# Accumulating the expert rows of a mixture-of-experts block into the output with one scatter after another

### What does this kernel compute?

```python
def ffn(x, router_w, expert_bias, gate_proj, up_proj, down_proj):
    logits = einsum('bsh,eh->bse', x, router_w) + expert_bias
    scores = softmax(logits, axis=-1)
    top_w, top_idx = top_k(scores, 4)
    top_w = top_w / sum(top_w, axis=-1, keepdims=True)
    g = einsum('bsh,khe->bske', x, gate_proj)      # 256 -> 224, per expert
    u = einsum('bsh,khe->bske', x, up_proj)
    out = einsum('bske,keh->bskh', silu(g) * u, down_proj)
    sel = take_along_axis(out, top_idx[..., None], axis=2)
    return sum(sel * top_w[..., None], axis=2)
# x: (1, 1024, 256) after attention; gb: a gate per column
h = layernorm(x) * (1 + cb) + sb
x = x + gb * ffn(h, ...)
```

### What was edited?

The router weights are stored as four more columns of xn_rows, so that each gathered row has them. VectorE picks the one weight that the row's choice names (hot_j has a 1 at it) and multiplies the hidden activations with it. The residual x_sb is stored to the output before the expert loop, and the scatters add their rows into the output (compute_op=ALU.add). Rows of two tiles can be of the same token, so each scatter waits for the one before. z_rows, its reading back and the sums at the end are gone. VectorE's loop over the tiles is unrolled.

```diff
-        xn_rows = dram("xn_rows", [T, E], F32)
-        z_rows = dram("z_rows", [TOPK * T, E], F32)
+        xn_rows = dram("xn_rows", [T, E + TOPK], F32)
...
         # SyncE
-            for s in range(4):
-                sp.wait_ge(scattered[s], 16 * len(range(s, MAX_TILES, 4)))
-            for t in range(NT):
-                sp.dma_start(z_sb[t], z_rows.rearrange("(j t p) e -> p t j e", p=P, j=TOPK)[:, t]).then_inc(z_in[t], 16)
-            for t in range(NT):
-                if t in SUM_DVE:
-                    sp.wait_ge(acc_done, SUM_DVE.index(t) + 1)
-                else:
-                    sp.wait_ge(acc_pool, SUM_POOL.index(t) + 1)
-                sp.dma_start(out[P * t:P * t + P, :], x_sb[:, t, :]).then_inc(out_stored, 16)
-            sp.wait_ge(out_stored, 16 * NT)
+            sp.wait_ge(x2_done, NT)
+            sp.dma_start(out.rearrange("(t p) e -> p t e", p=P), x_sb[:]).then_inc(out_stored, 16)
+            sp.wait_ge(w_top_done, 1)
+            sp.dma_start(xn_rows.rearrange("(t p) e -> p t e", p=P)[:, :, E:E + TOPK], top_w).then_inc(xn_stored, 16)
+            sp.wait_ge(scattered, 16 * MAX_TILES)
...
         # ScalarE
-            act.wait_ge(w_top_done, 1)
-            for t in SUM_POOL:
-                act.wait_ge(z_in[t], 16)
-                for j in range(TOPK):
-                    act.activation(z_sb[t][:, j, :], z_sb[t][:, j, :], ACT.Identity,
-                                   scale=top_w[:, t, j:j + 1]).then_inc(z_scaled, 1)
...
         # GpSimd
-            pool.wait_ge(tab_done, 1)
-            pool.wait_ge(xn_stored, 32)
+            pool.wait_ge(tab_done, 2)
+            pool.wait_ge(xn_stored, 48)
 
             def gather(n):
 
                 if n >= 4:
                     pool.wait_ge(xgT_ready, n - 3)
+                    pool.wait_ge(row_w_done, n - 3)
...
             def scatter(n):
 
                 pool.wait_ge(y_evac, n + 1)
-                pool.indirect_dma_start(z_rows, bass.IndirectOffsetOnAxis(ap=tab_i[:, n, 1:2].bitcast(U32), axis=0),
-                                        y_sb[:, n % 4, :], None, bounds_check=TOPK * T - 1,
-                                        oob_is_err=False).then_inc(scattered[n % 4], 16)
+                if n == 0:
+                    pool.wait_ge(out_stored, 16)
+                else:
+                    pool.wait_ge(scattered, 16 * n)
+                pool.indirect_dma_start(out, bass.IndirectOffsetOnAxis(ap=tab_i[:, n, 1:2].bitcast(U32), axis=0),
+                                        y_sb[:, n % 4, :], None, bounds_check=T - 1,
+                                        oob_is_err=False, compute_op=ALU.add).then_inc(scattered, 16)
...
-            for n, t in enumerate(SUM_POOL):
-                for j in range(TOPK):
-                    pool.wait_ge(z_scaled, TOPK * n + j + 1)
-                    ins = pool.tensor_tensor(x_sb[:, t, :], x_sb[:, t, :], z_sb[t][:, j, :], ALU.add)
-                    if j < TOPK - 1:
-                        link(ins)
-                ins.then_inc(acc_pool, 1)
...
         # VectorE
+            dve.tensor_scalar(tab_i[:, :, 1], tab_j, TOPK * T + T - 1, None, ALU.bitwise_and).then_inc(tab_done, 1)
+            link(dve.tensor_scalar(tab_j, tab_j, 10, TOPK - 1, ALU.logical_shift_right, ALU.bitwise_and))
+            link(dve.tensor_copy(tab_f, tab_j))
+            link(dve.tensor_tensor(hot_j, tab_f.unsqueeze(2).broadcast_to([P, NTAB, TOPK]),
+                                   c_experts[:, 0:TOPK].unsqueeze(1).broadcast_to([P, NTAB, TOPK]), ALU.is_equal))
+
+            def weigh(n):
+
+                dve.wait_ge(gathered[n % 4], 16 * (n // 4) + 16)
+                dve.tensor_tensor_reduce(picked[:, n % 4], xg[:, n % 4, E:], hot_j[:, n, :], 1.0, 0.0, ALU.mult, ALU.add,
+                                         row_w[:, n % 4:n % 4 + 1]).then_inc(row_w_done, 1)
...
-                    dve.tensor_tensor(hid[:, c % 2, :], silu[:, c % 2, :], ps[:, 2 + c % 2, INTER:2 * INTER],
-                                      ALU.mult).then_inc(hid_done, 1)
+                    dve.wait_ge(row_w_done, n + 1)
+                    dve.scalar_tensor_tensor(out=hid[:, n % 2, :], in0=silu[:, n % 2, :], scalar=row_w[:, n % 4:n % 4 + 1],
+                                             in1=ps[:, 2 + n % 2, INTER:2 * INTER], op0=ALU.mult,
+                                             op1=ALU.mult).then_inc(hid_done, 1)
...
                     if n - 2 >= 4:
-                        dve.wait_ge(scattered[s], (i + (c - 2) // 4) * 16)
+                        dve.wait_ge(scattered, (n - 5) * 16)
...
-            for t in SUM_DVE:
-                dve.wait_ge(z_in[t], 16)
-                for j in range(TOPK):
-                    ins = dve.scalar_tensor_tensor(out=x_sb[:, t, :], in0=z_sb[t][:, j, :], scalar=top_w[:, t, j:j + 1],
-                                                   in1=x_sb[:, t, :], op0=ALU.mult, op1=ALU.add)
-                    if j < TOPK - 1:
-                        link(ins)
-                ins.then_inc(acc_done, 1)
```

More of the change, by code:

```diff
@@ L53 @@
 OWN_DVE = (1, 3, 5, 7)
-SUM_DVE = (0, 1, 3, 4, 6, 7)
-SUM_POOL = (2, 5)
 MAX_TILES = (T * TOPK + NX * (P - 1)) // P
@@ L233, in adaln_block @@
         tab_i = late([P, NTAB, 2], I32)
+        hot_j = late([P, NTAB, TOPK])
+        tab_j = late([P, NTAB], I32)
         ended = late([NTAB, NX])
@@ L238, in adaln_block @@
         late = carver(probs[:].rearrange("p s n -> p (s n)"))
-        xg = late([P, 4, E])
+        xg = late([P, 4, E + TOPK])
+        row_w = late([P, 4])
+        picked = late([P, 4, TOPK])
         xT = late([P, 2, KE, P])
@@ L248, in adaln_block @@
         hot_hi = late([P, 2, tab_n, NTAB], BF16)
[L250 to L254, removed]
         ps = ctx.enter_context(nc.psum_tensor("ps", [P, 8, CH], F32))
@@ L368, in adaln_block @@
         y_evac = sem("y_evac")
[L369 to L373, removed]
+        scattered = sem("scattered")
+        row_w_done = sem("row_w_done")
         out_stored = sem("out_stored")
@@ L523, in _ @@
                 sp.wait_ge(xn_done[hf], TC)
-                sp.dma_start(xn_rows.rearrange("(t p) e -> p t e", p=P)[:, TC * hf:TC * hf + TC, :],
+                sp.dma_start(xn_rows.rearrange("(t p) e -> p t e", p=P)[:, TC * hf:TC * hf + TC, 0:E],
                              xn[:, TC * hf:TC * hf + TC, :]).then_inc(xn_stored, 16)
-            for s in range(4):
-                sp.wait_ge(scattered[s], 16 * len(range(s, MAX_TILES, 4)))
-            for t in range(NT):
-                sp.dma_start(z_sb[t], z_rows.rearrange("(j t p) e -> p t j e", p=P, j=TOPK)[:, t]).then_inc(z_in[t], 16)
-            for t in range(NT):
-                if t in SUM_DVE:
-                    sp.wait_ge(acc_done, SUM_DVE.index(t) + 1)
-                else:
-                    sp.wait_ge(acc_pool, SUM_POOL.index(t) + 1)
-                sp.dma_start(out[P * t:P * t + P, :], x_sb[:, t, :]).then_inc(out_stored, 16)
-            sp.wait_ge(out_stored, 16 * NT)
+            sp.wait_ge(x2_done, NT)
[3 more added lines that the diff above has]
+            sp.wait_ge(scattered, 16 * MAX_TILES)
         @block.scalar
@@ L1160, in _ @@
                                           op0=ALU.mult, op1=ALU.add))
[L1161 to L1170, removed]
-                                      ALU.mult, ALU.add).then_inc(xT_dve, 1)
[L1172 to L1175, removed]
-                    dve.tensor_tensor(hid[:, c % 2, :], silu[:, c % 2, :], ps[:, 2 + c % 2, INTER:2 * INTER],
-                                      ALU.mult).then_inc(hid_done, 1)
[L1178 to L1181, removed]
-                        dve.wait_ge(scattered[s], (i + (c - 2) // 4) * 16)
-                    dve.tensor_tensor(y_sb[:, s, :], ps[:, 6 + c % 2, 0:E], gates[:, 1, :], ALU.mult).then_inc(y_evac, 1)
@@ L1185, in _ @@
-            tiles(dve, tile, -1, MAX_TILES + 2)
-            for t in SUM_DVE:
-                dve.wait_ge(z_in[t], 16)
-                for j in range(TOPK):
-                    ins = dve.scalar_tensor_tensor(out=x_sb[:, t, :], in0=z_sb[t][:, j, :], scalar=top_w[:, t, j:j + 1],
-                                                   in1=x_sb[:, t, :], op0=ALU.mult, op1=ALU.add)
-                    if j < TOPK - 1:
-                        link(ins)
-                ins.then_inc(acc_done, 1)
+            link(dve.scalar_tensor_tensor(out=tab_j, in0=tab_f, scalar=-1.0, in1=tab_e, op0=ALU.add, op1=ALU.add))
@@ new lines, in _ @@
+            dve.tensor_scalar(tab_i[:, :, 0], tab_j, T - 1, None, ALU.bitwise_and).then_inc(tab_done, 1)
+            dve.tensor_scalar(tab_i[:, :, 1], tab_j, TOPK * T + T - 1, None, ALU.bitwise_and).then_inc(tab_done, 1)
[3 more added lines that the diff above has]
+                                   c_experts[:, 0:TOPK].unsqueeze(1).broadcast_to([P, NTAB, TOPK]), ALU.is_equal))
@@ new lines, in weigh, with tile @@
+            def weigh(n):
+                dve.wait_ge(gathered[n % 4], 16 * (n // 4) + 16)
```

(26 more changed lines are left out.)

### What does the profiler show before the change?

The page is one execution under the profiler, slowest core; times in us unless marked ns, Lnnn a source line. Parts: engine busy times, 40 slices in busy tenths (PEclk is TensorE's granted clock), DMA queues, the critical chain, the costliest instruction groups (busy, mean ns, idle before and its releaser), DMA issues.

```text
span 543.5 us, 9250 instructions
## 1 busy us (share of the span) xinstructions
PE 455.1 (84%) x2167; PEld 234.4 (43%) x2168; DVE 323.1 (59%) x1035; ACT 256.0 (47%) x407; POOL 227.5 (42%) x257
## 2 busy tenths in 40 slices
PE   3997769999999999999998886479998999799800
PEld 1773213343334334334333466236554656465500
DVE  3742997888898888888782165914332333243336
ACT  2264616676766667667657743023232333233211
POOL 5575792333333322233313000056665666465422
PEclk9597958999999999999999985579998999899965
DMA  8627445233332233222213011022222222133074
GB/s 196 246 59 237 166 181 202 98 102 104 104 97 76 82 102 102 92 88 92 87 53 102 1 39 40 0 68 69 73 68 66 70 69 76 55 84 67 0 245 141
DMA packets 29407, 53.02 MB, mean 98 GB/s; under 512 B 5144, under 2 KB 14030, under 8 KB 29383
## 3 DMA queue, kind: packets, MB, share of 16 engines
q1 hardware_dynamic: 20119, 30.35, 16.8%
q0 software_dynamic: 8720, 21.87, 13.9%
q10 hardware_dynamic: 544, 0.53, 0.3%
HBM read 38.47 MB, written 16.22 MB: 101 GB/s over the span
## 4 chain that ended last, share of the span: by engine, by line
PE 67%; DVE 11%; issue 8%; DMA 7%; another core or an unknown queue 2%; ACT 2%; SPq 1%; DVEq 0%; POOL 0%; ACTq 0%; POOLq 0%
PE ps L1489 13%; PE ps L1335 12%; PE ps L1371 11%; PE ps L1348 9%; PE ps L1499 7%; PE ps L1394 3%; DVE junk L986 3%; PE ps L1480 3%; PE ps L1230 2%; DMA w_dn<-in_Wq 2%; PE ps L1473 2%; DVE x_sb L1191 2%; DMA k_st<-z_rows 1%; PE ps L1434 1%
## 5 line engine op out<-in xcount | busy, mean ns | idle before, releaser
L986 DVE CUSTOM_DVE_ANT_0 junk<-ps,bias_t 128x512 bf16<-128x512 f32 x256 | 172.5, 686 | 50.8 <-PE ps L1335 48.7
L634 ACT ACTIVATE probs<-ps 128x1024 f32<-128x1024 f32 x128 | 130.4, 1025 | 81.2 <-PE ps L1357 36.6
L1335 PE MATMUL ps<-k_st,q_st 96*128 96x512 bf16 x256 | 103.5, 407 | 18.9 <-DVE mx L986 11.7
L1489 PE MATMUL ps<-w_gu,probs 128*128 x188 | 83.7, 569 | 0.0
L872 POOL DMA_INDIRECT probs<-xn_rows,bias_t x47 | 48.1, 1023 | 76.4 <-DVE bias_t L1162 62.1
L1348 PE MATMUL ps<-q_st,k_st 123*128 123x512 bf16 x256 | 78.4, 388 | 1.7 <-DMA q_st<-m_rows 1.6
L1335 PEld LDWEIGHTS ps<-k_st,q_st 96*128 96x128 bf16 x256 | 26.2, 102 | 105.8 <-DVE mx L986 87.4
L879 POOL DMA_INDIRECT z_rows<-probs,bias_t x47 | 48.1, 1023 | 52.9 <-DVE probs L1183 39.0
L1371 PE MATMUL ps<-probs,v_st 128*32 128x512 f32 x512 | 69.0, 611 | 0.6 <-ACT probs L634 0.6
L1176 DVE TENSOR_TENSOR probs<-probs,ps 128x224 f32<-128x224 f32 x47 | 18.2, 387 | 84.6 <-ACT probs L710 59.2
L766 POOL COPY v_st<-v_all 128x128 f32 (+1 forms) x16 | 4.6, 292 | 130.7 <-PE ps L1371 130.6
(11 more groups left out here) (193 smaller groups left out, 582.5 us busy)
## 6 DMA issues: line engine op xcount, KB each, us to landing
k_st<-k_rows SPq DMA_DIRECT2D x32, 192.0 KB
w_gu<-in_gate_proj POOLq DMA_DIRECT2D x16, 224.0 KB, 3.0
w_gu<-in_up_proj POOLq DMA_DIRECT2D x16, 224.0 KB, 3.3
w_dn<-in_down_proj POOLq DMA_DIRECT2D x16, 224.0 KB, 3.3
q_st<-q_rows SPq DMA_DIRECT2D x16, 192.0 KB
k_st<-z_rows SPq DMA_DIRECT2D x4, 512.0 KB, 5.9
al_rows<-w_gu SPq DMA_DIRECT2D x1, 1536.0 KB, 10.1
k_st<-al_rows SPq DMA_DIRECT2D x32, 48.0 KB
```

The costliest lines, as they stand in the source:

```text
L634: act.activation(probs[:, j % 4, :], ps_st[j % 2].rearrange("p b n -> p (b n)"), ACT.Exp).then_inc(exp_done, 1)
L986: dve.tensor_tensor_reduce(junk[:, half, :], ps_max[half], bias_t[:, g % 2, off:off + CH], 1.0, -3.0e38, ALU.add, ALU.max, mx[:, g % 2, q, ...
L1335: pe.matmul(ps_max[half], q_st[0:R_QK, s, q * P:q * P + P], k_st[0:R_QK, 0, s, CH * half:CH * half + CH], start=True, stop=True).then_inc( ...
L1489: last = pe.matmul(ps[:, 2 + c % 2, 0:2 * INTER], xT[:, c % 2, kk, :], w_gu[:, bass.ds(e, 1), kk, :].rearrange("p x n -> p (x n)"), start= ...
```

### How fast was the old version?

| | |
|---|---|
| Time, median of 3 | 540.05 us (536.22 to 541.86) |
| The profiled execution, its own time | 545.16 us |
| Its span | 543.5 us |
| TensorE busy, share of the span | 455.1 us, 84% |
| VectorE busy | 323.1 us, 59% |
| ScalarE busy | 256.0 us, 47% |
| GpSimd busy | 227.5 us, 42% |
| Indirect gathers (47), GpSimd time of one | 1.02 us |
| Indirect scatters (47), GpSimd time of one | 1.02 us |

### Did it help?

Run time went up by 7.5%.

The kernel became slower: 582.8 us in the median (575.8 to 584.7) against 542.1 us (536.2 to 546.8), a ratio of 1.0752 with a 95% interval of 1.0706 to 1.0798. The profiled execution of the changed kernel took 574.53 us (span 572.8 us) and was the quickest of its kind: its granted clock was 0.926 of full speed where the other executions had 0.90 to 0.92, and its expert loop began 7 us earlier than that of the kernel before (first scatter at 362.57 us against 369.56 us). That lead is the execution's and not the change's: where the mean granted clock up to the first scatter was 0.89, this scatter started at 368.9 to 371.0 us (three profiled executions, that of the kernel before among them), at 0.90 at 367.1 and 367.7, at 0.91 at 364.8 and at 0.92, in this execution, at 362.6.

A forecast was written before the change was run, and what follows sets the result against it. Each scatter waiting for the previous landing was to set the pace: 369.6 + 46 x 4.1 + 3.3 + 0.5 is 562 us profiled, 558 us in the median, range 530 to 588 us; 25 us saved against about 41 us lost.

The forecast's parts named there:

- the ring of waits: On GpSimd's queue each scatter waits until the one before has landed; predicted to set the pace, above 3.20 us per tile.
- the saved tail: After the last scatter has landed, reading z_rows back, weighted sums and stores: some 25 us, all on the path, go.
- The landing, estimated at 3.3 us: Time from an accumulating scatter's start until it has read its row in HBM and written it back, estimated at 3.3 us.
- a plain scatter's 2.11 us: Landing time of the last scatter before the change, starting at 516.66 us; taken as a plain scatter's landing.
- the read of each row in HBM: An accumulate must read its row in HBM before writing it back; a gather, which also reads HBM, took 2.80 us.
- The period of 4.1 us: Start to start of chained scatters in the expert loop: 0.76 + 3.3, about 4.1 us, against 3.20 us before.
- The issue time in the ring, taken as 0.76 us: On GpSimd, from the event waited for to the indirect DMA's start: 0.76 us (0.02, 0.03 and 0.71).
- The end of the kernel: After the last scatter's start the forecast sum adds only 3.3 + 0.5 us.
- From the span to the median: The profiled execution ran 3.5 us above the median, so 562 us there was taken as 558 us in the median.
- the added work of VectorE and the two stores ahead of the loop: Weighting per tile fits VectorE's idle time; the x_sb copy and weights' store lie before the tables are ready at 353.5 us.
- The way to the other side: Accumulate lands like a plain scatter, 2.9 us period hides behind TensorE, about 516 us; faster by over 1% had 0.27.

### Why was the prediction right in its mechanism and wrong in its size?

The prediction was 558 us; the kernel took 582.8 us. The main cause of the measured outcome: each accumulating scatter waits for the landing of the one before (the ring), and a landing with 128 rows takes about 3.8 us, so that the scatters of full tiles, those with 128 rows, follow each other after 4.67 us, where before the change TensorE needed 2.85 us for an undisturbed tile and 3.20 us on average. Taking the wait away and nothing else that matters (accumulating scatters, every row to a place of its own in both kernels) brought the time from 581.1 to 519.5 us, from 1.071 to 0.959 times the kernel before. Keeping the wait and making the scatters plain gave 529.5 us. It takes both: the wait costs 6 us on plain scatters and 61 us on accumulating ones.

- **That the ring of waits would set the pace and outweigh the saved tail** was right. The loop from first to last scatter grew from 147.1 to 203.4 us; the tail behind the last scatter shrank from 26.8 to 6.8 us.
- **The landing, estimated at 3.3 us, is the step that failed.** With 128 rows it measured about 3.8 us. The estimate was built on a plain scatter's 2.11 us, read off the last scatter of the kernel before. That one belongs to an empty tile, since the loop runs over the worst case of 47 tiles and the last seven have no rows: the windows over it show 1 GB/s. With serial plain scatters the period (from one scatter's start to the next) was 2.94 us in empty tiles and 3.34 us in full ones, so rows add 0.40 us. Making empty scatters accumulating lifts the period from 2.94 to 3.54 us, by 0.60 us; GpSimd's writing of the descriptors grew by about as much (1.59 against 1.02 us), a term the prediction didn't have. Rows and accumulate together leave another 0.73 us, the remainder: 2.94 + 0.40 + 0.60 + 0.73 = 4.67. Whether the read of each row in HBM, for which the prediction had added its 1.2 us, takes that remainder was not measured by itself.
- **The period of 4.1 us** came out at 4.42 us on average over full, part-filled and empty tiles (medians 4.67, 4.40 and 3.54 us). On 46 intervals that is 203.4 instead of 188.6 us, 15 us of the miss. The issue time in the ring, taken as 0.76 us, measured 0.86 us. So most of the error in a full tile's period, 0.57 us, was the landing's, and by luck the part-filled and empty tiles hid nearly half of it in the average, which is 0.32 us too low.
- **The end of the kernel** was counted with 3.8 us after the start of the last scatter and took 6.8 us, 3 us more. An empty scatter lands after 2.7 us; what fills the other 4.1 us the trace doesn't show.
- **From the span to the median** the prediction subtracted 4 us, because the profiled execution of the kernel before lay above its median (545.16 us, with a granted clock of 0.90). The sum for the span, 562 us, stands against 572.8 us, an execution with an early loop and a clock of 0.926. Executions with clocks of 0.903 to 0.911 had spans of 576 to 583 us, and the median time is 582.8 us. The first scatter starts at 362.6 to 371.0 us in the profiled executions of the changed kernel and its variants, so some 8 us of such a difference have nothing to do with the change. The miss of 24.8 us is made up of 14.8 us in the loop, 3.0 us at the end and 14.0 us in this step (4.0 us subtracted, and 10.0 us by which the median lies above the span of the profiled execution), less the 7.0 us by which that execution began its loop early.
- **That the added work of VectorE and the two stores ahead of the loop would not show** was right: with plain scatters that don't wait for one another, and all else of the change in place, the kernel took 523.2 us. That is about 20 us below the kernel before in the same rounds (15 to 25 by the interval of the ratio), which is what deleting the read-back and the sums is worth; the prediction had 25.
- **The way to the other side** was priced too low. If an accumulate landed as fast as a plain scatter, the prediction put the period at 2.9 us, hidden behind TensorE, and the time at about 516 us. With the ring kept and the scatters plain, full tiles followed each other after 3.34 us and the kernel took 529.5 us, still faster than the 545.4 us of the kernel before beside it.
- **The gather** issued while a scatter is in flight looked like a part of the long landing, since the quick landings at the end have none. With the gathers left out the time stayed at 581.9 us and the periods were the same. Those tiles also were the empty ones, and that was all of it.

The Trainium skill, in "DMA: Bandwidth & Descriptors", section "Rules for kernel authors", says why the ring is there: an accumulate reads its destination and writes it later, nothing guards the bytes in between, and one has to wait for the earlier DMA's semaphore. No run here let two accumulates meet on one row, so no trace shows a lost sum.

The same page, in "Anatomy of one DMA — SWDGE (gpsimd) path", gives a DMA issued by GpSimd about 2.0 us plus its bytes over 436 GB/s; for 128 rows of 1 KB an estimate from it is 2.3 us. The serial plain scatters fit it nearly: a period of 3.34 us less the 0.86 us between landing and next start leaves 2.5 us. The accumulating ones, at 3.8 us, don't.

### What carries over to other kernels?

A wait on the one before turns a DMA's landing time, which costs nothing in a stream, into the pace of the loop. Before chaining scatters, set landing plus issue time (here 3.8 + 0.86 us for 128 accumulating rows of 1 KB) against the time per tile of the loop without the chain, stalls included, here 3.15 to 3.20 us on average. Plain scatters at 3.34 us in full tiles nearly hide: the wait cost 6 us in all.

Take a landing time from a transfer that moves data. In a loop padded to its worst case the last iterations are the easiest to read and the least like the others; the GB/s column of a window over them tells.

### What did the runs show of the hardware that was not expected?

- An accumulating indirect scatter costs GpSimd 1.59 us where the plain one costs 1.02 us, and the software queue moved 13,232 packets instead of 8,720 for the same bytes: 4,512 more, or 96 for each of the 47 scatters. Empty ones have them too: windows over a single empty scatter show 144 packets for an accumulating one and 48 for a plain one.

```profile
q0 software_dynamic: 8720, 21.97, 14.8%
```

```profile
q0 software_dynamic: 13232, 21.97, 20.4%
```

The first line is from the page of the kernel with plain scatters that don't wait, the second from that with accumulating ones (packets, MB, share of 16 engines).

- An indirect DMA with every row out of bounds still lands no sooner than 2.1 us (plain) or 2.7 us (accumulating) after its start; skipping the data saved 0.4 us of a plain landing and 1.1 us of an accumulating one.
- A gather of 128 rows on the same queue, issued in a scatter's flight, did not delay the scatter's landing: 4.67 us per full tile with it and without it.
- The free accumulating kernel was as fast as the free plain one (519.5 against 523.2 us), though GpSimd was slower per tile (a period of 3.25 against 2.82 us in full tiles). The plain loop had single intervals of 4.3 to 5.5 us that the steadier one lacked. In one of them, at 379.7 us, four matmuls of the gate and up products took 2.27 us of the chain instead of 1.54 us, at full granted clock; what causes that is not shown.
